# Expert tiles of 256 rows in place of 128 in a sorted mixture-of-experts stage

## The chip, the cores and the metric

One Trainium2 chip, one core of it. The metric is the device time of one execution in microseconds (us), from the first to the last instruction with what lies around them. The kernel is one program with eight stages of a small transformer; the change touches one of them, the routed feed-forward network of layer 0.

## What is computed

A chain of four layers on x, 64 sequences of 128 tokens of width 128 (8192 tokens). Each layer adds a cross-attention and then a feed-forward part, both of the layer-normed x. The part that matters here is the first feed-forward part, a top-2 mixture of 8 experts (the shapes and the way the kernel computes it):

```python
# x: 8192 tokens x 128, E = 8 experts, W1: (8, 128, 512), W2: (8, 512, 128)
x = x + L0_ffn(layernorm(x))
# L0_ffn: probabilities = softmax(x @ choice.T); the two best experts of each token;
# y[token] = sum over its two experts e of  p_e * silu(x[token] @ W1[e]) @ W2[e]
```

So 16,384 (token, expert) rows go through two products each. The number of rows per expert is known only at run time.

## The kernel before

**Routing (`route`, in `experts`).** The kernel computes the experts' numbers of rows, gives every expert a run of whole tiles of 128 rows, and scatters the normalised tokens, with four more columns (probabilities, expert, token number), into the HBM tensor `sorted`, 128 scatters by GpSimd (line 1122). `TILES` = 136 tiles are enough for any outcome (16384/128 + 8). What is left over in a tile is blank. `expert_i` holds each tile's expert, `spare` where the blank rows' results go. In the attention stage before it, SyncE fills `sorted` with zeros, one part for each group of four sequences.

**Products (`grouped`).** The tiles are worked off in 34 quads of four (`over_quads`: two quads, a loop over 15 times two, two quads). The five engines run their own programs and meet by semaphores:

- SyncE loads the 512 rows of a quad (`load`, line 1159), two quads ahead at most: it waits until the quad's row numbers of two before are made (`rows_ready`).
- TensorE turns a quad's rows (`turn`, line 1181, 4 transposes into one bank of `XT`), and for each tile does `first` (line 1192, 12 matmuls of 128 columns: 4 chunks of the 512 hidden values, 3 products of float16 halves each) and `second` (line 1203, 12 matmuls of 128 columns). The weights lie at an address that hangs on the tile's expert, so TensorE's sequencer reads it into a register first (`expert`, line 1175), and works out addresses between the matmuls. The order is: `first` of tile i+1, then `second` of tile i; the turn of the next quad stands between the two in the first tile of a quad.
- ScalarE takes `XT` as float16 (`tokens`, line 1234), and for each tile does the silu (line 1239, 512 columns out of PSUM) and its float16 part (line 1242).
- VectorE makes the low halves (line 1260), weighs the result (line 1295), and makes weights and row numbers for the next quad (`tails`, lines 1274 to 1283).
- GpSimd scatters each tile's 128 result rows into `chosen` (line 1325), from where `merge` adds them to x.

`H` (hidden values) and `Y` (results) are two PSUM banks each, used in turn. `apart` only raises a counter. The order on each engine is the order of the code; nothing plans it.

## Time and profile before

| | |
|---|---|
| median of 3 runs | 2609.57 us (2607.14 to 2611.49) |
| the profiled execution | 2605.22 us, its span 2602.8 us |
| granted TensorE clock, mean | 0.883 of 2.4 GHz |
| scatter into `sorted` | 472 to 637 us |
| expert products (`grouped`) | 642 to 1111 us |

The profile was taken in one execution of its own. PE is TensorE's matmuls, PEld its weight loads, PEldq what its sequencer does itself; DVE is VectorE, ACT ScalarE, POOL GpSimd, SP SyncE. In a row, "idle before <-X" is the idle time of the engine ahead of these instructions and what ended it; "issue" means that nothing the profile shows was waited for. Engines that are not the bottleneck may idle at no cost.

### The profile page before, as it was taken

The numbers are of one execution on the slowest core, as the hardware profiler recorded it, in microseconds if no ns is written. First come the engines' busy times: TensorE is split into PE (matmuls) and PEld (weight loads), VectorE is DVE, ScalarE is ACT, GpSimd is POOL, SyncE is SP. The second block draws the span as 40 slices with busy tenths as digits, with TensorE's granted clock in tenths as the row PEclk, the third lists the DMA queues.
The fourth block names the chain that finished last, engine by engine and source line by source line (L and its number), as shares of the span: only waits on it lengthen the run. The fifth ranks groups of instructions, "written<-read, shape, count | busy, mean of one in ns | idle before, by whom it ended". The sixth has DMA issues, their size and how long they took to land. (4 is left out here: it accounts for less than half of the span.)

```text
span 2602.8 us, 82103 instructions
## 1 busy us (share of the span) xinstructions
PE 1826.2 (70%) x29541; PEld 1381.9 (53%) x29542; DVE 1490.0 (57%) x3229; ACT 1253.2 (48%) x1901; POOL 921.5 (35%) x981
## 2 busy tenths in 40 slices
PE   2899997000766666719999454588888676999976
PEld 1677766000555555506777322366666564777754
DVE  5677764500333333356777788455555485677778
ACT  1677663000443333306666347455555463677742
POOL 2333320575232322353443022333233154433415
PEclk9999995555999999958999775699999897999989
DMA  5232231111111111241111000011111000111101
GB/s 211 73 83 73 74 83 33 38 54 54 36 40 40 38 39 39 94 139 59 63 59 52 15 0 0 32 50 42 42 50 50 2 0 16 63 49 62 57 19 52
DMA packets 128478, 135.22 MB, mean 52 GB/s; under 512 B 15152, under 2 KB 115504, under 8 KB 127024
## 3 DMA queue, kind: packets, MB, share of 16 engines
q1 hardware_dynamic: 119856, 115.11, 14.1%
q0 software_dynamic: 8448, 17.58, 2.0%
q8 instruction: 134, 2.20, 0.4%
q14 instruction: 40, 0.33, 0.0%
HBM read 36.68 MB, written 30.95 MB: 26 GB/s over the span
## 5 line engine op out<-in xcount | busy, mean ns | idle before, releaser
L704 DVE TENSOR_REDUCE att_top<-bank 128x8 bf16<-128x960 f32 x512 | 591.0, 1154 | 452.9 <-PE bank L421 259.9
L648 ACT ACTIVATE att_probs<-bank 120x1024 f32<-120x1024 f32 x384 | 393.5, 1025 | 296.5 <-PE bank L482 296.5
L482 PE MATMUL bank<-neg_ident,att_top 128*128 128x128 bf16 x4096 | 322.5, 222 | 1.2 <-issue 1.2
L496 PE MATMUL bank<-att_probs,att_v_pad 120*32 120x128 f32 x8192 | 279.0, 277 | 1.0 <-ACT att_probs L648 1.0
L818 POOL CAST att_k_part<-att_k_full 128x480 f16<-128x480 f32 x64 | 37.3, 583 | 652.5 <-ACT att_k_full L624 458.7
L482 PEld LDWEIGHTS bank<-neg_ident,att_top 128*128 128x128 bf16 x4096 | 233.8, 99 | 55.4 <-issue 3.9
L1325 POOL DMA_INDIRECT chosen<-moe_out,moe_to_row x136 | 139.9, 1029 | 333.6 <-DVE moe_out L1295 317.7
L1260 DVE SCALAR_TENSOR_TENSOR moe_h_part<-moe_hid,moe_h_part 128x512 f16<-128x512 f32 x136 | 94.4, 694 | 285.4 <-ACT moe_h_part L1242 285.1
L1192 PE MATMUL bank<-moe_x_part,moe_w_part 128*128 128x128 f16 x1632 | 155.1, 232 | 135.5 <-issue 114.6
L496 PEld LDWEIGHTS bank<-att_probs,att_v_pad 120*32 120x32 f32 x8192 | 209.8, 110 | 40.3 <-issue 32.9
L421 PE MATMUL bank<-att_k_stack,att_q_stack 32*128 32x120 f16 x4096 | 199.4, 216 | 37.0 <-DVE att_top L704 19.5
L421 PEld LDWEIGHTS bank<-att_k_stack,att_q_stack 32*128 32x128 f16 x4096 | 116.0, 93 | 205.4 <-issue 197.9
L428 PE MATMUL bank<-att_q_stack,att_k_stack 32*128 32x128 f16 x4096 | 206.5, 217 | 18.6 <-ACT att_probs L646 7.0
L1192 PEld LDWEIGHTS bank<-moe_x_part,moe_w_part 128*128 x1632 | 117.6, 100 | 176.9 <-issue 158.8
L646 ACT ACTIVATE att_probs<-bank,bias,keep 120x1024 f32<-120x1024 f32 x128 | 154.2, 1205 | 95.3 <-PE bank L482 95.3
L1234 ACT ACTIVATE moe_x_part<-bank 128x512 f16<-128x512 f32 x34 | 20.3, 597 | 298.8 <-PE bank L1181 298.8
L1122 POOL DMA_INDIRECT sorted<-rows_out,route_index x128 | 124.1, 969 | 110.4 <-DVE route_index L1079 68.8
L1239 ACT ACTIVATE moe_hid<-bank 128x512 f32<-128x512 f32 x136 | 81.0, 596 | 163.0 <-PE bank L1192 163.0
L1181 PE MATMUL bank<-ident,moe_rows 128*128 128x128 f32 x136 | 25.3, 317 | 185.0 <-DMA moe_rows<-sorted 184.9
L1203 PE MATMUL bank<-moe_w_part,moe_h_part 128*128 x1632 | 146.7, 222 | 10.0 <-DVE moe_h_part L1260 4.3
L428 PEld LDWEIGHTS bank<-att_q_stack,att_k_stack 32*128 32x128 f16 x4096 | 127.7, 93 | 38.4 <-issue 33.6
L1203 PEld LDWEIGHTS bank<-moe_w_part,moe_h_part 128*128 128x128 f16 x1632 | 118.6, 99 | 32.6 <-issue 11.4
(282 smaller groups left out, 3688.6 us busy)
## 6 DMA issues: line engine op xcount, KB each, us to landing
att_q_stack<-att_q_part SPq DMA_DIRECT2D x256, 128.0 KB, 2.1
att_k_stack<-att_k_part SPq DMA_DIRECT2D x256, 120.0 KB, 2.1
sorted<-blank SPq DMA_DIRECT2D x16, 561.0 KB, 5.7
moe_rows<-sorted SPq DMA_DIRECT2D x34, 264.0 KB, 3.0
merge_y<-chosen SPq DMA_DIRECT2D x32, 256.0 KB, 3.6
rows_out<-in_ctx SPq DMA_DIRECT2D x4, 1920.0 KB, 16.0
x_res<-in_x SPq DMA_DIRECT2D x4, 1024.0 KB, 9.0
out<-x_res SPq DMA_DIRECT2D x16, 256.0 KB, 2.0
```

The costliest lines, as they stand in the source:

```text
L421: return t.matmul(S[:, gg, j * TK:(j + 1) * TK], q_stack[par][rows, j, b * P:(b + 1) * P], k_stack[par][rows, j, b * TK:(b + 1) * TK], sta ...
L428: t.matmul(T[:, gg, j * P:(j + 1) * P], k_stack[par][rows, j, b * TK:b * TK + P], q_stack[par][rows, j, b * P:(b + 1) * P], start=j == 0, ...
L482: last = t.matmul(T[:, gg, j * P:(j + 1) * P], top[u % 2][:, gg, j:j + 1].to_broadcast([P, P]), C.neg_ident[:], start=False, stop=j == PAR ...
L496: last = t.matmul(WEIGHED[32 * j:32 * j + 32, half * P:(half + 1) * P], v_pad[par][0:TK, 8 * b + PART * half + j, gg, :], probs[(2 * b + h ...
L646: last = a.activation(o, i, ACT.Exp, bias=C.bias0[0:TK, batch(n, b)], scale=C.keep0[0:TK, batch(n, b)])
L648: last = a.activation(o, i, ACT.Exp, scale=LIFT ** -2)
L704: v.tensor_reduce(top[u % 2][:], S[:, :, 0:GK].rearrange("p g (j k) -> p g j k", j=PART), AX.X, ALU.max)\
L1122: g.indirect_dma_start(C.sorted[:, :], bass.IndirectOffsetOnAxis(index[k][:, b:b + 1], 0), C.rows_out[:, b, :], None)\
L1192: last = t.matmul(H[i % 2][:, c * P:(c + 1) * P], C.w1_part[:, bass.ds(e * (2 * FC * P) + (w * FC + c) * P, P)], x_part[par][:, x, i * P:( ...
L1203: last = t.matmul(Y[i % 2][:, 0:D], h_part[i % 2][:, h, c, :], C.w2_part[:, bass.ds(e * (2 * FC * D) + (w * FC + c) * D, D)], start=c == 0 ...
L1260: return v.scalar_tensor_tensor(out=out, in0=full, scalar=lift, in1=hi, op0=ALU.mult, op1=ALU.subtract)
L1325: nc.gpsimd.indirect_dma_start(C.chosen[:, :], bass.IndirectOffsetOnAxis(to_row[par][:, i:i + 1], 0), out[i][:], None)\
```

## The change

A tile is now 256 rows (`WIDE`), so that 72 of them always suffice (16384/256 + 8), in 36 pairs of two. A pair has the 512 rows of a quad, so loads, turns and `tokens` keep their size. Per wide tile there is one register read where two tiles had two; `first` is 12 matmuls of 256 columns, into two PSUM banks; silu, float16 part and low half are one instruction of 1024 columns each; `second` is 24 matmuls of 128 columns, a side of 128 rows after the other; the two sides are weighed and scattered apart as before. `sorted` grows from 17,408 to 18,432 rows. `XT` has 2 banks, `H` 2 of two banks, `Y` 2.

```diff
-TILES = 136
-QUADS = TILES // 4
+TILES = 72
+WIDE = 2 * P
+PAIRS = TILES // 2
...
-        XT, H, Y = C.bank[0:2], C.bank[2:4], C.bank[4:6]
+        XT, H, Y = C.bank[0:2], [C.psum[:, 2:4, :], C.psum[:, 4:6, :]], C.bank[6:8]
+        H = [b.rearrange("p a f -> p (a f)") for b in H]
...
                     for c in range(FC):
                         for k, (w, x) in enumerate(((0, 0), (0, 1), (1, 0))):
...
+                            last = t.matmul(H[i][:, c * WIDE:(c + 1) * WIDE], C.w1_part[:, bass.ds(e * (2 * FC * P) + (w * FC + c) * P, P)],
+                                            x_part[par][:, x, i * WIDE:(i + 1) * WIDE], start=c % 2 == 0 and k == 0, stop=c % 2 == 1 and k == 2)
...
+                    for side in range(2):
+                        for c in range(FC):
+                            for k, (h, w) in enumerate(((0, 0), (0, 1), (1, 0))):
+                                last = t.matmul(Y[i][:, side * D:(side + 1) * D], h_part[i][:, h, c, side * P:(side + 1) * P],
...
-                def quad(q, par, h, is_first, last_quad):
-                    now = expert(q * 4)
-                    for i in range(4):
-                        if i < 3:
-                            ahead = expert(q * 4 + i + 1)
-                            first(q, i + 1, par, ahead)
-                        elif not last_quad:
-                            ahead = expert(q * 4 + 4)
-                            first(q + 1, 0, 1 - par, ahead)
-                        if i == 0 and not last_quad:
-                            turn(q + 1, 1 - par, h + par)
-                        second(q, i, now)
-                        now = ahead
+                def pair(q, par, h, is_first, last_pair):
+                    now, ahead = expert(q * 2), expert(q * 2 + 1)
+                    first(q, 1, par, ahead)
+                    if not last_pair:
+                        turn(q + 1, 1 - par, h + par)
+                    second(q, 0, now)
+                    if not last_pair:
+                        first(q + 1, 0, 1 - par, expert(q * 2 + 2))
+                    second(q, 1, ahead)
...
+                def pair(q, par, h, is_first, last_pair):
+                    hidden_values(q, 0)
+                    if not last_pair:
+                        tokens(q + 1, 1 - par)
+                    hidden_values(q, 1)
```

On TensorE's instruction stream, before, inside the loop, from the last matmuls of one tile's `second` (L1203) to the first of the next `first` (L1192); ISA and REGISTER_ALU are address arithmetic of the sequencer, TENSOR_LOAD is the register read:

```order
L1203 REGISTER_ALU
L1203 MATMUL bank<-moe_w_part,moe_h_part 128x128 x2
L1203 REGISTER_ALU
L1203 MATMUL bank<-moe_w_part,moe_h_part 128x128
L1203 REGISTER_ALU
L1203 MATMUL bank<-moe_w_part,moe_h_part 128x128 x2
L1175 ISA
L1175 TENSOR_LOAD moe_expert_i
L1175 ISA x2
L1192 ISA
L1192 MATMUL bank<-moe_x_part,moe_w_part 128x128 x2
```

The same after, at the head of the loop, where the second products have line 1207, the register read 1178 and the first products 1195:

```order
L1207 MATMUL bank<-moe_w_part,moe_h_part 128x128
L1207 REGISTER_ALU
L1207 MATMUL bank<-moe_w_part,moe_h_part 128x128 x14
L903 UNCONDITIONAL_BRANCH
L903 ISA
L1178 TENSOR_LOAD moe_expert_i
L1178 ISA x3
L1178 TENSOR_LOAD moe_expert_i
L1178 ISA x2
L1195 ISA
L1195 MATMUL bank<-moe_x_part,moe_w_part 128x256 x2
```

The 12 matmuls of a tile's second side now stand without arithmetic between them (x14 with the last two of the first side), two reads follow each other at the head of a pair as they did at the head of a quad, and the first products have 256 columns.

ScalarE, the first quad before (L1239 silu, L1242 its float16 part, L1234 `tokens` of the next quad):

```order
L1239 ACTIVATE moe_hid<-bank 128x512
L1242 ACTIVATE moe_h_part<-moe_hid 128x512
L1234 ACTIVATE moe_x_part<-bank 128x512
L1239 ACTIVATE moe_hid<-bank 128x512
L1242 ACTIVATE moe_h_part<-moe_hid 128x512
L1239 ACTIVATE moe_hid<-bank 128x512
L1242 ACTIVATE moe_h_part<-moe_hid 128x512
L1239 ACTIVATE moe_hid<-bank 128x512
L1242 ACTIVATE moe_h_part<-moe_hid 128x512
```

And after, the first pair:

```order
L1239 ACTIVATE moe_hid<-bank 128x1024
L1242 ACTIVATE moe_h_part<-moe_hid 128x1024
L1234 ACTIVATE moe_x_part<-bank 128x512
L1239 ACTIVATE moe_hid<-bank 128x1024
L1242 ACTIVATE moe_h_part<-moe_hid 128x1024
```

`tokens` of the next pair stands, as before, behind the first tile's two activations; behind it comes one wide tile's pair of activations, where three narrow tiles' came.

VectorE, the second quad before (L1260 low halves, L1295 weighing):

```order
L1260 SCALAR_TENSOR_TENSOR moe_h_part<-moe_hid,moe_h_part 128x512
L1260 SCALAR_TENSOR_TENSOR moe_x_part<-bank,moe_x_part 128x512
L1295 TENSOR_SCALAR moe_out<-bank,moe_weight 128x128
L1260 SCALAR_TENSOR_TENSOR moe_h_part<-moe_hid,moe_h_part 128x512
L1295 TENSOR_SCALAR moe_out<-bank,moe_weight 128x128
L1260 SCALAR_TENSOR_TENSOR moe_h_part<-moe_hid,moe_h_part 128x512
L1295 TENSOR_SCALAR moe_out<-bank,moe_weight 128x128
L1260 SCALAR_TENSOR_TENSOR moe_h_part<-moe_hid,moe_h_part 128x512
L1295 TENSOR_SCALAR moe_out<-bank,moe_weight 128x128
```

And the second pair after:

```order
L1260 SCALAR_TENSOR_TENSOR moe_x_part<-bank,moe_x_part 128x512
L1260 SCALAR_TENSOR_TENSOR moe_h_part<-moe_hid,moe_h_part 128x1024
L1300 TENSOR_SCALAR moe_out<-bank,moe_weight 128x128 x2
L1260 SCALAR_TENSOR_TENSOR moe_h_part<-moe_hid,moe_h_part 128x1024
L1300 TENSOR_SCALAR moe_out<-bank,moe_weight 128x128 x2
```

The low half of the next rows (`moe_x_part`) now stands ahead of the low half of the pair's second tile; before, it stood behind that of the quad's second tile.

## Rows read from the trace of the kernel before

**Rows 1.** The stages by windows: span, busy us and count of each engine, clock, DMA.

```profile
500.00:640.00 140.00, 0.00 (x0) 0.00 (x0) 0.00 (x0) 0.00 (x0) 102.51 (x108) 0.50 0.16 52
656.00:1100.00 444.00, 303.67 (x3264) 239.87 (x3263) 163.62 (x459) 175.18 (x293) 135.81 (x132) 0.97 0.16 47
```

**Rows 2.** Who waited for whom between 656 and 1100 us: total, times, longest.

```profile
PE bank L1192 <- issue: 112.5, 99, 2.0
PE bank L1192 <- ACT moe_hid L1239: 18.8, 26, 0.8
PE bank L1203 <- DVE moe_h_part L1260: 4.1, 7, 0.6
```

**Rows 3.** Timeline, one quad at full clock: start, us, engine, instructions.

```profile
704.12 1.13 PE L1192 MATMUL bank<-moe_x_part,moe_w_part 128*128 128x128 f16 x12 [1.91 <-issue]
...
705.26 0.63 PE L1181 MATMUL bank<-ident,moe_rows 128*128 128x128 f32 x4
705.72 1.09 PE L1203 MATMUL bank<-moe_w_part,moe_h_part 128*128 x12
705.92 0.60 ACT L1234 ACTIVATE moe_x_part<-bank 128x512 f16<-128x512 f32 x1 [3.44 <-PE bank L1181]
706.42 0.59 ACT L1239 ACTIVATE moe_hid<-bank 128x512 f32<-128x512 f32 x1
707.04 0.63 ACT L1242 ACTIVATE moe_h_part<-moe_hid 128x512 f16<-128x512 f32 x1
...
714.87 1.07 PE L1203 MATMUL bank<-moe_w_part,moe_h_part 128*128 x12
...
717.48 0.72 PE L1192 MATMUL bank<-moe_x_part,moe_w_part 128*128 128x128 f16 x7 [1.53 <-issue]
```

**Rows 4.** Line 1175 between 656 and 1100 us: ns min/median/max.

```profile
L1175 PEldq TENSOR_LOAD <-moe_expert_i x164: 297/306/451, 655.9 to 1097.7; - x164
```

**Rows 5.** Timeline, the head of a quad at half clock, and a run without arithmetic.

```profile
758.16 1.46 PE L1192 MATMUL bank<-moe_x_part,moe_w_part 128*128 128x128 f16 x12 [1.95 <-issue]
...
760.26 1.23 PE L1203 MATMUL bank<-moe_w_part,moe_h_part 128*128 x12
761.58 1.10 PE L1192 MATMUL bank<-moe_x_part,moe_w_part 128*128 128x128 f16 x12
...
300.68 0.62 PE L482 MATMUL bank<-neg_ident,att_top 128*128 128x128 bf16 x8
```

**Rows 6.** Groups by shape, whole span: count, busy us, mean ns.

```profile
L648 ACT ACTIVATE att_probs<-bank 120x1024 f32<-120x1024 f32 x384 | 393.5, 1025 | 296.5 <-PE bank L482 296.5
L646 ACT ACTIVATE att_probs<-bank,bias,keep 120x1024 f32<-120x1024 f32 x128 | 154.2, 1205 | 95.3 <-PE bank L482 95.3
...
L1242 ACT ACTIVATE moe_h_part<-moe_hid 128x512 f16<-128x512 f32 x136 | 85.6, 629 | 4.3
L1239 ACT ACTIVATE moe_hid<-bank 128x512 f32<-128x512 f32 x136 | 81.0, 596 | 163.0 <-PE bank L1192 163.0
L1260 DVE SCALAR_TENSOR_TENSOR moe_h_part<-moe_hid,moe_h_part 128x512 f16<-128x512 f32 x136 | 94.4, 694 | 285.4 <-ACT moe_h_part L1242 285.1
```

**Rows 7.** Timeline, start and end of the stage.

```profile
652.27 0.60 ACT L1234 ACTIVATE moe_x_part<-bank 128x512 f16<-128x512 f32 x1 [2.04 <-PE bank L1181]
...
1107.29 0.69 DVE L1260 SCALAR_TENSOR_TENSOR moe_h_part<-moe_hid,moe_h_part 128x512 f16<-128x512 f32 x1 [2.06 <-ACT moe_h_part L1242]
...
1108.26 1.07 PE L1203 MATMUL bank<-moe_w_part,moe_h_part 128*128 x12 [1.18 <-DVE moe_out L1295]
...
1109.37 0.35 DVE L1295 TENSOR_SCALAR moe_out<-bank,moe_weight 128x128 f32<-128x128 f32 x1 [1.13 <-PE bank L1203]
```

**Rows 8.** Line 1234, all instructions: ns, first and last start, shape.

```profile
L1234 ACT ACTIVATE moe_x_part<-bank x34: 597/597/598, 645.9 to 1087.6; 128x512 f16<-128x512 f32 x34
```

**Rows 9.** Line 1325, all instructions: ns, first and last start.

```profile
L1325 POOL DMA_INDIRECT chosen<-moe_out,moe_to_row x136: 952/957/1467, 656.4 to 1110.5; - x136
```

**Rows 10.** Line 1159, the loads of 512 rows, from issue to landing.

```profile
DMA to landing us min/median/max: 2.8/3.0/3.2
```

More of the change, by code:

```diff
@@ L918, in experts @@
         C.expert_i = sb("expert_i", [P, TILES], I32)
[L919 removed]
+        C.spare = sb("spare", [P, 2 * TILES])
         route(nc, C, A)
@@ L1160, in load, with pair @@
                         .then_inc(loaded[par], 16)
-                def quad(q, par, h, first, last_quad):
+                def pair(q, par, h, first, last_pair):
                     load(q, par, h)
-                over_quads(sp, quad)
+                over_pairs(sp, pair)
                 for k in range(2):
@@ L1232, in tokens @@
                     act.wait_ge(xT_psum, q + 1)
-                    wait(act, hidden, 4 * (q - 1))
+                    wait(act, hidden, 2 * (q - 1))
                     a.activation(x_part[par][:, 0, :], XT[par][:, :], ACT.Copy, scale=X_LIFT).then_inc(x_hi, 1)
                 def hidden_values(q, i):
-                    act.wait_ge(hidden, 4 * q + i + 1)
-                    wait(act, h_split, 4 * q + i - 1)
-                    a.activation(hid[i % 2][:], H[i % 2][:, :], ACT.Silu, scale=1.0 / (X_LIFT * W_LIFT)).then_inc(silus, 1)
-                    act.wait_ge(silus, 4 * q + i + 1)
-                    wait(act, y_ready, 4 * q + i - 1)
-                    a.activation(h_part[i % 2][:, 0, :, :].rearrange("p c s -> p (c s)"), hid[i % 2][:], ACT.Copy, scale=H_LIFT)\
+                    act.wait_ge(hidden, 2 * q + i + 1)
+                    wait(act, h_split, 2 * q + i - 1)
+                    a.activation(hid[i][:], H[i], ACT.Silu, scale=1.0 / (X_LIFT * W_LIFT)).then_inc(silus, 1)
+                    act.wait_ge(silus, 2 * q + i + 1)
+                    wait(act, y_ready, 2 * q + i - 1)
+                    a.activation(h_part[i][:, 0, :, :].rearrange("p c s -> p (c s)"), hid[i][:], ACT.Copy, scale=H_LIFT)\
                         .then_inc(h_hi, 1)
                 tokens(0, 0)
-                def quad(q, par, h, is_first, last_quad):
-                    for i in range(4):
-                        hidden_values(q, i)
-                        if i == 0 and not last_quad:
-                            tokens(q + 1, 1 - par)
-                over_quads(act, quad)
+                def pair(q, par, h, is_first, last_pair):
[3 more added lines that the diff above has]
+                    hidden_values(q, 1)
+                over_pairs(act, pair)
             @block.vector
@@ L1285, in split_hidden @@
                 def split_hidden(q, i):
-                    dve.wait_ge(h_hi, 4 * q + i + 1)
-                    low(h_part[i % 2][:, 1, :, :].rearrange("p c s -> p (c s)"), hid[i % 2][:], H_LIFT,
-                        h_part[i % 2][:, 0, :, :].rearrange("p c s -> p (c s)")).then_inc(h_split, 1)
+                    dve.wait_ge(h_hi, 2 * q + i + 1)
+                    low(h_part[i][:, 1, :, :].rearrange("p c s -> p (c s)"), hid[i][:], H_LIFT,
+                        h_part[i][:, 0, :, :].rearrange("p c s -> p (c s)")).then_inc(h_split, 1)
                 def weigh(q, i, par):
-                    dve.wait_ge(y_ready, 4 * q + i + 1)
+                    dve.wait_ge(y_ready, 2 * q + i + 1)
                     if i == 0:
                         dve.wait_ge(weights_ready, q + 1)
-                    wait(dve, stored[i], 16 * q)
-                    v.tensor_scalar(out[i][:], Y[i % 2][:, 0:D], weight[par][:, i, :], 1.0 / (H_LIFT * W_LIFT), ALU.mult, ALU.mult)\
-                        .then_inc(y_read, 1)
+                    for side in range(2):
+                        k = 2 * i + side
+                        wait(dve, stored[k], 16 * q)
+                        if side == 0:
+                            apart(dve, C)
+                        v.tensor_scalar(out[k][:], Y[i][:, side * D:(side + 1) * D], weight[par][:, k, :], 1.0 / (H_LIFT * W_LIFT),
+                                        ALU.mult, ALU.mult).then_inc(y_read, 1)
                 split_tokens(0, 0)
@@ L1300, in _, with pair @@
                 split_hidden(0, 0)
[L1302 to L1311 removed]
+                def pair(q, par, h, is_first, last_pair):
+                    if not last_pair:
+                        split_tokens(q + 1, 1 - par)
+                    split_hidden(q, 1)
+                    weigh(q, 0, par)
+                    if not last_pair:
+                        split_hidden(q + 1, 0)
+                    weigh(q, 1, par)
+                    if not last_pair:
                         tails(q + 1, 1 - par, h + par)
[L1314 removed]
+                over_pairs(dve, pair)
             @block.gpsimd
             def _(pool):
[L1319 removed]
+                def pair(q, par, h, is_first, last_pair):
                     pool.wait_ge(rows_ready, q + 1)
@@ L1326, in quad @@
                             .then_inc(stored[i], 16)
-                over_quads(pool, quad)
+                over_pairs(pool, pair)
                 for i in range(4):
-                    pool.wait_ge(stored[i], 16 * QUADS)
+                    pool.wait_ge(stored[i], 16 * PAIRS)
 def merge(nc, C):
```

64 lines of the change are left out of this document (24 added, 40 removed).

## The prediction

> **What bounds the kernel now.** I read the windows first, to see which stage the change is in and which engine works there. In the expert stage TensorE is busy for 304 of 444 us, VectorE and ScalarE for under 180, GpSimd for 136, and the clock is at 0.97 of full [rows 1]. No engine is full, so the next view is who waited for whom. The first products (line 1192) waited 112.5 us with the releaser "issue", that is for nothing on another engine, and only 18.8 us for ScalarE; the second products (line 1203) waited 4.1 us for VectorE [rows 2]. So TensorE is held by its own sequencer. The timeline of one quad shows how. One tile's 12 matmuls of 128 columns take 1.13 or 1.07 us [rows 3]; less the 0.22 us that the last of them lasts, 0.85 to 0.91 us lie between the first start and the last. Eight matmuls without address arithmetic take 0.62 us, (0.62 - 0.22) / 7 = 0.057 us each [rows 5]; eleven such steps would be 0.63. The rest is arithmetic between the matmuls. Then comes the register read: between the end of line 1203 (714.87 + 1.07 = 715.94) and the next line 1192 (717.48) TensorE stands for 1.53 us, and for 1.91 us where the loop's branch is passed too [rows 3]. Both gaps hold two reads of 0.31 us each with their own arithmetic and checks [rows 4]; gaps with one read are about half as long (112.5 / 99 = 1.14 on the average of both kinds [rows 2]). I take 0.76 us for a read with what belongs to it, half of 1.53. A quad has five reads, 3.8 us.
>
> The period of a quad: `tokens` starts at 652.27 in the first quad [rows 7] and last at 1087.6, the 34th time [rows 8]; (1087.6 - 652.27) / 32 = 13.60 us. From the first `tokens` (645.9) to the last scatter's start (1110.5) [rows 8, 9] are 464.6 us: 6.4 ahead of the first full period, 32 periods, 22.9 behind.
>
> **The change, for one pair.** It has 512 rows as a quad. TensorE's sequencer gets: 3 reads for 5 (-1.5 us), two `first` with arithmetic for four, and two `second` whose second side has none. I follow one pair from the first matmul of `first` of its second tile, t = 0.
>
> 1. 12 matmuls of 256 columns. No row has that width in float16. Twice 0.057 less the part that doesn't grow bounds it from above at 0.114; at half clock 128 columns take (1.46 - 0.31) / 11 = 0.105 us [rows 5], the same array time. I take 0.107: the sequencer's 0.08 each lies under it. 1.28 us.
> 2. The turn of the next pair, then `tokens`: ScalarE starts 0.66 us after the turn's first matmul (705.26 to 705.92 [rows 3]): t = 1.94.
> 3. ScalarE is in order, so the silu of the second tile comes after `tokens`, 0.50 later (705.92 to 706.42): 2.44. Its 1024 columns out of PSUM: 1.025 us by the nearest row, an exp of 120 x 1024, and at most 1.205, the one with bias and scale by partition [rows 6]. 3.47.
> 4. Float16 part: 0.629 for 512 [rows 6]; the slope of the rows out of PSUM, (1.025 - 0.596) / 512, gives 1.06 for 1024, twice the row 1.26. I take 1.08, with 0.03 ahead of it: 4.58.
> 5. Low half on VectorE: 0.694 for 512 [rows 6]; no wider row of this kind. By step 4's ratio (1.08 / 0.629) it is 1.19, at most twice the row, 1.39; I take 1.23, nearer the first since fixed parts are paid once there too. It starts 0.03 later: 5.84. TensorE takes it up after 0.28 (1107.98 to 1108.26 [rows 7]): `second` starts at 6.12.
> 6. What TensorE did meanwhile: turn to 1.74, `second` of the first tile to about 3.1, one read, `first` of the next pair from about 3.8 to 5.1. It has nothing more; it now **waits about 1.0 us for VectorE**, a wait that hardly exists today.
> 7. `second`: first side 0.85 to its last start, second side 12 x 0.056 = 0.67: last start at 7.64.
> 8. Two reads, every other time with a branch: from the last start to the next first matmul 1.53 + 0.22 = 1.75 and 1.91 + 0.22 = 2.13, mean 1.94: 9.58. But the second side leaves the sequencer free to run ahead: at half clock, where the array is slower than the sequencer, line 1192 follows at 761.58 on a line 1203 that ends at 760.26 + 1.23 = 761.49, its read wholly hidden [rows 5]. Here up to the second side's 0.67 us can be hidden; I take 0.28.
>
> So **the period is 9.3 us**, between 8.9 (all of 0.67 hidden) and 10.1 (nothing hidden, 0.18 + 0.18 + 0.16 us more in steps 3 to 5).
>
> At step 7 two prices can be weighed. The row says 0.057 us for a matmul with its weight load. The Trainium skill, "TensorE: Matmul & The Clock Gate", section "Back-to-back issue gap", gives about 81 ns for such a pair at 128 columns in a sustained stream. By the skill's figure the second side would take 12 x 0.024 = 0.3 us more and the sum below would end 10 us later.
>
> On the other engines nothing fills up. ScalarE has 2 x (1.03 + 1.08) + 0.6 = 4.8 us a pair; VectorE 0.7 + 2 x 1.23 + four weighings of 0.35 [rows 7] and the small steps, under 6; GpSimd four scatters of 1.03 (135.8 / 132 [rows 1]), 4.1; all under 9.3. VectorE's low half for the next pair's first tile ends at about 8.8 and is needed a turn later at 11. The loads have a loop of their own, see the rivals.
>
> **Start, end and what lies outside.** Start: two wide `first` at half clock stand ahead of the second turn, 12 x 0.105 = 1.26 us more each, of which a hidden read gives back 0.6: 8.3 for 6.4. End, from the last `tokens` (t = 1.94): next `first` at 9.3, its last start 10.5, silu to 11.8, float16 part to 12.9, low half to 14.1, `second` 14.4 to 15.9, weighings to 16.9, and of the last two scatters, 0.96 each [rows 9] and by my estimate 1.3 apart, the second starts at 17.85: 15.9 us. The stage is 8.3 + 34 x 9.3 + 15.9 = **340.4 us for 464.6: -124.2**. That more rows are worked off (36 x 512 for 34 x 512, +5.9%) is in the 34 periods (a pair more on each side).
>
> Routing: VectorE's steps over the tiles get shorter, but the stage ends with GpSimd's scatters; from 500 to 640 us VectorE does nothing at all [rows 1], so zero, and if those scatters were not there it would be 1 or 2 us of gain. The zeros for `sorted` are 6% more bytes behind each group's own transfers in the attention stage, on a queue that moves little; zero. The table, the barriers and all other stages stay.
>
> The profiled execution took 2605.2 us; 2605.2 - 124.2 = 2481.0. The median of the three runs is 4.4 us above it, so I forecast **2485 us** for a median.
>
> **Rivals.**
>
> - *A, as worked out*: period 8.9 to 9.6, so 2472 to 2496 us (each 0.1 us of period is 3.4 us). 0.56.
> - *B, the wide chain is dearer*: steps 3 to 5 cost nearer twice the narrow instruction, or some handover adds to them, and nothing of the reads is hidden: period 9.6 to 10.3, 2496 to 2520. For it: steps 3 to 5 are on the path now, with no slack. Against: fixed parts are paid once. 0.25.
> - *C, the chain doesn't bind*: step 6's wait isn't there, since chain and sequencer overlap better than I think. Then the period is that of TensorE alone, 9.3 - 1.0 = 8.3: 2451 us. Against: ScalarE and VectorE work in order. 0.08. A page's rule bears on the same step: the Trainium skill, "Perfetto Trace Analysis", section "Optimizing Scalar/DVE Operations", says that where these engines aren't saturated but cause bubbles on others, breaking instructions up may get work done sooner. By that rule the 1024-column instructions are a loss in themselves, and narrow ones would end near C.
> - *D, the clock*: the waits of 1.0 and 1.6 us in each period leave TensorE at half clock for good. At half clock the columns before `tokens` cost 1.28 + 0.43 more, `second` 24 x 0.105 = 2.5 for 1.5, less 0.3 better hidden: period 11.8, 2605.2 - 464.6 + 10 + 34 x 11.8 + 18 = 2570, with the 4.4 about 2574. For it: the clock falls now at the head of some quads, after a stand of 1.95 us [rows 5]. Against: it stays at 0.97 with stands of that length [rows 1], and each period now has more columns in less time. 0.07. The Trainium skill, "TensorE: Matmul & The Clock Gate", section "A second HAM failure mode: psum-queue depth-cycling", tells of a kernel whose small idles between groups of matmuls made the clock swing.
> - *E, slower*: the loads bind. A load waits for the row numbers made two pairs before, so two periods must hold: the turn, the way to `tails` at the pair's end (about 8.7 us together), and the load. At 9.3 the load has 18.6 - 8.7 = 9.9 us; it takes 3.0 [rows 10] at a DMA share of 0.16 [rows 1]. The kernel gets slower only from a period of (464.6 - 24.2) / 34 = 12.95 us on, a load of 17.2 us. If the period stayed at 13.6, the two pairs more would give 2631. 0.03, and 0.01 for a result in between that can't be told from no change.
>
> **Numbers.** 2485 us. A and most of B hold 8 in 10: 2470 to 2515, where the low end takes in a little of C. Runs of this kernel agree to about 0.1 or 0.2%, so 0.2% is what can be told. Faster by over 0.2% is A to D, 0.96; within it 0.01; slower 0.03.
>
> **What would show it.** In the profile after: last `tokens` minus the second one over 34 is 9.3; silu, float16 part and low half at 1.03, 1.08 and 1.23 us; line 1207 now waits for the low half about 1 us in every pair, 35 us in all, where it was 4.1; the "issue" wait of line 1195 falls from 112.5 to about 36 x 2 us; matmuls of 256 columns 0.107 apart; the last scatter starts near 986 us. Wrong if the period is over 9.6 (then steps 3 to 5 or 8 tell which), if the clock in the stage is under 0.9, or if the turn waits for a load.

## The result, and the profile after

The changed kernel takes a median of **2449.6 us** (2445.5 to 2454.7, 4 runs), the kernel before 2608.6 us (2607.1 to 2611.5, 4 runs): a ratio of 0.939, interval 0.937 to 0.941. The forecast was 2485 us with a range of 2470 to 2515, so the direction was right and the time lies 20 us below the range's low end. The profiled execution took 2452.5 us (span 2450.4) for 2605.2 before, 152.8 us less.

Where the 152 us of span went, stage by stage:

| stretch | before | after | difference | forecast |
|---|---|---|---|---|
| the expert stage, first `tokens` to last scatter | 464.6 | 328.4 | -136.2 | -124.2 |
| third attention, from the last product ahead of it to the first start behind it | 420.3 | 397.7 | **-22.6** | 0 |
| from the last scatter on: `merge` and the second attention | 349.7 | 352.0 | +2.3 | 0 |
| all that stands behind the third attention | 543.0 | 546.1 | +3.1 | 0 |
| the rest | | | +1 | 0 |

The forecast for this execution was 2605.2 - 124.2 = 2481.0; the stage ended 12 us better, and 22.6 us came from a stage that the change doesn't touch.

**The expert stage.** All instructions of a line in the kernel after: count, ns min/median/max, first and last start, shape. They answer to [rows 6, 8, 9].

```profile
L1234 ACT ACTIVATE moe_x_part<-bank x36: 597/597/598, 646.2 to 957.9; 128x512 f16<-128x512 f32 x36
L1239 ACT ACTIVATE moe_hid<-bank x72: 1017/1024/1026, 650.6 to 966.1; 128x1024 f32<-128x1024 f32 x72
L1242 ACT ACTIVATE moe_h_part<-moe_hid x72: 1056/1057/1057, 651.7 to 967.1; 128x1024 f16<-128x1024 f32 x72
L1260 DVE SCALAR_TENSOR_TENSOR moe_h_part<-moe_hid,moe_h_part x72: 1224/1225/1227, 652.7 to 968.2; 128x1024 f16<-128x1024 f32 x72
L1329 POOL DMA_INDIRECT chosen<-moe_out,moe_to_row x144: 952/959/1942, 658.7 to 974.6; - x144
```

The second `tokens` starts at 653.7 and the last, 34 pairs later, at 957.9: the period is 304.2 / 34 = **8.95 us** (forecast 9.3). The last scatter starts at 974.6 us (forecast 986). The three wide instructions take 1.024, 1.057 and 1.225 us. The windows of the kernel after, with the columns of [rows 1]: the clock doesn't fall once from 656 to 960 us, and TensorE is busy for 224 of 304 us.

```profile
656.00:960.00 304.00, 223.84 (x2591) 190.33 (x2590) 163.16 (x408) 157.95 (x171) 144.63 (x136) 1.00 0.24 71
```

Who waited for whom between 656 and 970 us (total us, times, longest), to be held against [rows 2]:

```profile
PE bank L1195 <- issue: 38.4, 35, 1.4
PE bank L1207 <- DVE moe_out L1300: 33.0, 35, 2.1
PE bank L1195 <- ACT moe_hid L1239: 12.2, 34, 0.4
```

The wait for the sequencer fell from 112.5 to 38.4 us, and the wait for VectorE ahead of the second products rose from 4.1 to 33.0. The longest single wait, 2.1, stands at the stage's end; in the periods it is 0.9 a pair. The view names the weighing (L1300) as its releaser. The timeline of one pair shows that it can't be that: at 809.68, when L1207 starts, the weighings begun at 809.32 still run, while the low half ended at 808.18 + 1.23 = 809.41, 0.27 us earlier, the handover of [rows 7].

```profile
800.95 1.74 PE L1207 MATMUL bank<-moe_w_part,moe_h_part 128*128 x24 [0.91 <-DVE moe_out L1300]
...
803.59 1.48 PE L1195 MATMUL bank<-moe_x_part,moe_w_part 128*128 128x256 f16 x12 [0.90 <-issue]
804.91 0.60 PE L1184 MATMUL bank<-ident,moe_rows 128*128 128x128 f32 x4
805.34 1.57 PE L1207 MATMUL bank<-moe_w_part,moe_h_part 128*128 x24
805.54 0.60 ACT L1234 ACTIVATE moe_x_part<-bank 128x512 f16<-128x512 f32 x1 [3.27 <-PE bank L1184]
806.04 1.02 ACT L1239 ACTIVATE moe_hid<-bank 128x1024 f32<-128x1024 f32 x1
807.09 1.06 ACT L1242 ACTIVATE moe_h_part<-moe_hid 128x1024 f16<-128x1024 f32 x1
807.32 1.48 PE L1195 MATMUL bank<-moe_x_part,moe_w_part 128*128 128x256 f16 x12 [0.41 <-ACT moe_hid L1239]
808.18 1.23 DVE L1260 SCALAR_TENSOR_TENSOR moe_h_part<-moe_hid,moe_h_part 128x1024 f16<-128x1024 f32 x1 [1.31 <-ACT moe_h_part L1242]
809.32 0.60 DVE L1300 TENSOR_SCALAR moe_out<-bank,moe_weight 128x128 f32<-128x128 f32 x2
809.68 1.73 PE L1207 MATMUL bank<-moe_w_part,moe_h_part 128*128 x24 [0.88 <-DVE moe_out L1300]
```

With t = 0 at 803.59 the forecast's steps can be read off: `tokens` at 1.95 (forecast 1.94), silu 2.45 (2.44), float16 part 3.50 (3.47), low half 4.59 (4.58), its end 5.82 (5.84), `second` 6.09 (6.12). The first products' matmuls lie (1.48 - 0.27) / 11 = 0.110 us apart (0.107). What differs comes behind: from the start of `second` to the next first products lie 803.59 - 800.95 = 2.64 us where no branch stands between; step 7 and 8 make 1.52 + 1.75 - 0.28 = 2.99.

**The third attention.** The three largest waits of TensorE with the releaser "issue", in the kernel before (1639.4 to 2059.7 us), and then in the kernel after (1506.5 to 1904.2 us):

```profile
PE bank L445 <- issue: 23.0, 30, 1.3
PE bank L421 <- issue: 13.9, 5, 3.0
PE bank L453 <- issue: 11.7, 16, 1.1
```

```profile
PE bank L421 <- issue: 14.4, 5, 3.2
PE bank L482 <- issue: 8.0, 16, 0.8
PE bank L509 <- issue: 2.5, 7, 0.6
```

L445 and L453 are small mask products (32 rows) that stand among the score products; L482 and L509 are products elsewhere in the same loop body. The 46 stalls, 34.7 us, at the mask products are gone, and 23 smaller ones, 10.5 us, stand at other lines. Their difference, 24.2 us, is the stage's 22.6 within 2. It is not the clock: the mean granted clock is 0.93 in this stretch before and 0.91 after. In the timeline of before, TensorE alone, one of them stands between two equal instructions, with no wait on another engine between them:

```profile
1783.96 0.21 PE L453 MATMUL bank<-neg_big,mask_less 32*128 32x128 bf16 x1
1784.93 0.21 PE L453 MATMUL bank<-neg_big,mask_less 32*128 32x128 bf16 x1 [0.76 <-issue]
```

Counting TensorE's instructions in program order (a matmul with its weight load as two), the stalls of over 0.35 us ahead of a weight load of this loop fall nearly all at these places. The fourth column is the remainder of the place after division by 256. Where the count begins is a matter of choice; what counts are the steps and the equal remainders.

```
        place   line  mod 256  times  us in total
before  14152   L445    72      4      3.7
before  14409   L445    73      5      4.1
before  14664   L445    72      6      5.6
before  14921   L453    73      6      4.8
before  15177   L453    73      6      5.5
before  15432   L445    72      6      5.6
after   13384   L545    72      3      2.0
after   14665   L482    73      4      2.9
after   14920   L482    72      6      4.1
```

Four stalls before (3.0 us) and four after (1.9) stand elsewhere. The steps are of 256 instructions or a multiple, with the same place within each, up to once in each of the loop's six turns. The instruction queue brings the code; its row for this stage (times, MB, share), before:

```profile
q8 instruction: 69, 1.13, 1.1%
```

That is 16.4 KB at a time, 69 times, after as before; if one transfer is one step, an instruction has 64 bytes. The change takes 543 instructions from TensorE's program, 2 x 256 + 31, so everything behind it lies 31 places further back within its block. The Trainium skill, "Runtime: NRT & Kernel Launch", section "Instruction fetch mechanics", says that instructions come in blocks of 256 and that crossing into the next is mostly hidden. The block size agrees; the cost does not: 29 stalls of the five fullest places before come to 25.6 us, about 0.9 us each, the ten of the two fullest after to 7.0.

### The profile page after: what moved, and what is told of

It is laid out like the page before. It is cut to its first block and busy times, and to the rows that moved or that the text cites. A ratio compares the mean times of both kernels' runs of the same rounds, so it can differ in the third digit from the quotient of the medians.

```text
span 2450.4 us, 79048 instructions
## 1 busy us (share of the span) xinstructions
PE 1752.5 (72%) x28877; PEld 1335.4 (54%) x28878; DVE 1489.7 (61%) x3185; ACT 1238.3 (51%) x1775; POOL 936.1 (38%) x989
## 5 line engine op out<-in xcount | busy, mean ns | idle before, releaser
L482 PE MATMUL bank<-neg_ident,att_top 128*128 128x128 bf16 x4096 | 327.7, 223 | 8.3 <-issue 8.0
L482 PEld LDWEIGHTS bank<-neg_ident,att_top 128*128 128x128 bf16 x4096 | 235.8, 99 | 65.0 <-issue 13.6
L1329 POOL DMA_INDIRECT chosen<-moe_out,moe_to_row x144 | 152.5, 1059 | 184.7 <-DVE moe_out L1300 152.4
L1234 ACT ACTIVATE moe_x_part<-bank 128x512 f16<-128x512 f32 x36 | 21.5, 597 | 308.4 <-PE bank L1184 308.4
L1260 DVE SCALAR_TENSOR_TENSOR moe_x_part<-bank,moe_x_part 128x512 f16<-128x512 f32 x36 | 24.9, 691 | 210.0 <-ACT moe_x_part L1234 210.0
L428 PEld LDWEIGHTS bank<-att_q_stack,att_k_stack 32*128 32x128 f16 x4096 | 127.6, 93 | 38.4 <-issue 33.5
L1195 PE MATMUL bank<-moe_x_part,moe_w_part 128*128 128x256 f16 x864 | 109.0, 277 | 52.3 <-issue 38.4
L1207 PE MATMUL bank<-moe_w_part,moe_h_part 128*128 x1728 | 121.0, 219 | 33.9 <-DVE moe_out L1300 33.0
L1260 DVE SCALAR_TENSOR_TENSOR moe_h_part<-moe_hid,moe_h_part 128x1024 f16<-128x1024 f32 x72 | 88.2, 1225 | 92.3 <-ACT moe_h_part L1242 92.3
L1207 PEld LDWEIGHTS bank<-moe_w_part,moe_h_part 128*128 128x128 f16 x1728 | 108.1, 97 | 48.2 <-issue 43.4
L654 ACT ACTIVATE att_sums_out<-bank 128x256 f32<-128x256 f32 x256 | 98.4, 384 | 60.6 <-PE bank L496 57.6
```

Of the source, the lines that this page charges most:

```text
L428: t.matmul(T[:, gg, j * P:(j + 1) * P], k_stack[par][rows, j, b * TK:b * TK + P], q_stack[par][rows, j, b * P:(b + 1) * P], start=j == 0, ...
L482: last = t.matmul(T[:, gg, j * P:(j + 1) * P], top[u % 2][:, gg, j:j + 1].to_broadcast([P, P]), C.neg_ident[:], start=False, stop=j == PAR ...
L1195: last = t.matmul(H[i][:, c * WIDE:(c + 1) * WIDE], C.w1_part[:, bass.ds(e * (2 * FC * P) + (w * FC + c) * P, P)], x_part[par][:, x, i * W ...
L1207: last = t.matmul(Y[i][:, side * D:(side + 1) * D], h_part[i][:, h, c, side * P:(side + 1) * P], C.w2_part[:, bass.ds(e * (2 * FC * D) + ( ...
L1260: return v.scalar_tensor_tensor(out=out, in0=full, scalar=lift, in1=hi, op0=ALU.mult, op1=ALU.subtract)
L1329: nc.gpsimd.indirect_dma_start(C.chosen[:, :], bass.IndirectOffsetOnAxis(to_row[par][:, i:i + 1], 0), out[i][:], None)\
```

## The experiments

The account from the two profiles: the stage itself gained 136 us by steps 1 to 7 and a better hidden step 8, and the other 22.6 us hang on the place of TensorE's code. The rival for the 22.6 us: something in the data or the state that the changed stage leaves behind. All ratios are against the kernel before on the same chip.

| kernel | median us | ratio, interval | expert stage | period | third attention |
|---|---|---|---|---|---|
| before | 2608.6 | | 464.6 | 13.60 | 420.3 |
| after | 2449.6 | 0.939, 0.937 to 0.941 | 328.4 | 8.95 | 397.7 |
| a_pad541 | 2523.4 | 0.969, 0.967 to 0.970 | 328.4 | 8.95 | 420.3 |
| a_pad29 | 2475.9 | 0.951, 0.948 to 0.954 | 328.5 | 8.95 | 420.7 |
| b_pad223 | 2582.6 | 0.991, 0.989 to 0.993 | 467.2 | 13.68 | 392.4 |
| a_early | 2421.3 | 0.929, 0.928 to 0.931 | 303.4 | 8.18 | 395.4 |
| a_inter | 2442.2 | 0.937, 0.934 to 0.939 | 326.2 | 8.92 | 391.3 |
| a_half | 2433.2 | 0.934, 0.931 to 0.936 | 317.9 | 8.66 | 391.7 |
| a_first128 | 2474.4 | 0.949, 0.946 to 0.951 | 329.4 | 9.01 | 416.5 |
| a_share | 2463.4 | 0.944, 0.942 to 0.946 | 319.4 | 8.70 | 417.7 |
| a_head | 2510.4 | 0.962, 0.960 to 0.964 | 362.7 | 9.93 | 420.7 |
| a_early_fit58 | 2389.6 | 0.916, 0.914 to 0.918 | 302.8 | 8.18 | 363.6 |
| a_early_fit85 | 2391.3 | 0.917, 0.915 to 0.918 | 302.6 | 8.18 | 363.9 |
| a_best | 2368.8 | 0.908, 0.906 to 0.910 | 280.3 | 7.54 | 361.6 |

(One of the three executions of a_share took 6159 us, for a reason that isn't known; the ratio is of the other two.)

### The place of the code: a_pad541, a_pad29, b_pad223

Counter increments on TensorE in `merge`, where it has no work, move all later code and nothing else. 541 with the two branches that the block brings are the whole 543; 29 with them are the 31; the third shifts the kernel *before* by 225, which has nearly the effect of taking away 31.

```diff
+            @block.tensor
+            def _(pe):
+                for _i in range(541):      # 29; 223 in the kernel before
+                    apart(pe, C)
```

Expected of a_pad541:

> The changed kernel with 541 counter increments on TensorE in the merge stage, where it idles; with two branches that the added program brings, that is as many TensorE instructions as the change removed (543), so every later TensorE instruction stands at its old place in the code. Nothing else changes. Theory P (code place): the 22.5 us that the third attention (from the last instruction of the quantised feed-forward part to the tree's first) lost between the two profiles hang on where TensorE's code lies; with the old places it takes 420 us again, TensorE waits about 35 us with releaser issue ahead of lines 445 and 453, and the total is 2449.6 + 22 + up to 15 for the increments. Rival Q: the 22.5 us come from something else that the change left behind (addresses, the state of the chip, the other engines' code); the third attention stays at 398 us.

Of a_pad29:

> As a_pad541, with 29 increments and two branches: 31 instructions, 543 less twice 256. Theory P1: only the place within a block of 16384 bytes (256 instructions of 64) matters, the size of each instruction transfer in the trace; then the third attention takes 420 us here too, total 2472. Theory P2: a longer measure matters, not the place in the block; then it stays near 398 and the total near 2450.

Of b_pad223:

> The kernel before (tiles of 128 rows) with 223 increments and two branches on TensorE in the merge stage: 225, which with 543 is three times 256, so that later code lies as in the changed kernel within its block. P1: the third attention falls from 420 to 398 us and the total from 2608.6 to 2587 or, if the increments aren't hidden, 2595. P2 or Q: 420 and 2608 or above.

Measured: the third attention takes 420.3 us with 541 and 420.7 with 29, the 420.3 of before to within 0.4; and 392.4 in the kernel before once it is shifted. The expert stage doesn't move in the first two. The third attention's waits, a_pad29 first, then b_pad223:

```profile
PE bank L453 <- issue: 20.4, 32, 1.1
PE bank L421 <- issue: 13.2, 5, 2.7
PE bank L445 <- issue: 12.8, 19, 1.3
```

```profile
PE bank L509 <- issue: 6.6, 13, 0.7
PE bank L482 <- issue: 3.0, 10, 0.5
```

The stalls return to the mask products with the place, and leave them with it, whichever expert stage ran before, and 29 increments do what 541 do, so only the place within a block matters. So the code's place is shown to be what the third attention gained by, and the rival falls. The size holds within some 6 us: kernels with the very same TensorE code differ by that (below). Why a stall costs more at the mask products than at L482 was only argued: VectorE waits for the scores that the masks complete. The 541 increments cost 44 us in `merge` themselves (395.7 us for `merge` and the second attention, for 352.0), so a_pad29 is the clean one of the two.

### The sequencer at a pair's end: a_inter, a_head

Step 8 let 0.28 us of the two reads be hidden under the second side, and the profile shows about 0.63. a_inter makes the sides the innermost loop, so that no run of 12 matmuls without arithmetic stands ahead of the reads.

```diff
-                    for side in range(2):
-                        for c in range(FC):
-                            for k, (h, w) in enumerate(((0, 0), (0, 1), (1, 0))):
+                    for c in range(FC):
+                        for k, (h, w) in enumerate(((0, 0), (0, 1), (1, 0))):
+                            for side in range(2):
```

> The changed kernel with the two sides of a wide tile's second products taken in turn matmul by matmul (side innermost) instead of one side after the other; the same 24 matmuls and 8 address steps. My account of the period: the address steps all stand in the first side, so that the sequencer is through with a tile 0.6 us before the array and the register reads begin under the second side. Here the steps are spread over the whole tile: second products 0.1 us shorter, but the reads no longer hidden; the period rises from 8.95 to 9.3 or 9.4, the stage by 12 to 15 us. Rival: the reads were hidden by something else (the queue ahead of the array), and the period stays at 8.95 or falls to 8.85. The code has the same length, so the third attention stays at 398 us either way.

That expectation failed: the period is 8.92, not 9.3 or more. From the start of `second` to the next first products lie 802.04 - 799.48 = 2.56 us, a little less than with the sides apart:

```profile
799.48 1.50 PE L1207 MATMUL bank<-moe_w_part,moe_h_part 128*128 x24 [0.94 <-DVE moe_out L1300]
...
802.04 1.48 PE L1195 MATMUL bank<-moe_x_part,moe_w_part 128*128 128x256 f16 x12 [1.06 <-issue]
```

So the place of the address steps within `second` doesn't matter. When the sequencer reads stands in the traces (ns min/median/max, first and last start of the two reads): after, a_inter, and the kernel before at 714.87:

```profile
L1178 PEldq TENSOR_LOAD <-moe_expert_i x2: 301/302/302, 801.9 to 802.7; - x2
```

```profile
L1178 PEldq TENSOR_LOAD <-moe_expert_i x2: 298/299/300, 800.4 to 801.1; - x2
```

```profile
L1175 PEldq TENSOR_LOAD <-moe_expert_i x2: 302/306/310, 715.8 to 716.6; - x2
```

From the start of `second` to the first read it is 0.9 to 1.0 us in all three (800.95 to 801.9, 799.48 to 800.4, 714.87 to 715.8), and from the first read to the next first products 1.6 to 1.7 us (to 803.59, 802.04 and 717.48). So it is a sum of the sequencer's work alone: the address steps of one `second`, as many in a narrow one as in a wide one, then the two reads. The array needs 24 x 0.056 = 1.34 us for the 24 matmuls of a wide one; the sequencer is through its steps before that, and begins the reads while the array still works, where in the kernel before it began them with the last matmul.

a_head adds a third read at the head of a pair, to price one:

```diff
                     now, ahead = expert(q * 2), expert(q * 2 + 1)
+                    ahead = expert(q * 2 + 1)
```

> The changed kernel with one register read more at the head of each pair, whose value takes the place of the same value. If the sequencer's time from the second products to the next first products sets the period, the read adds its whole 0.76 us: period 9.7, stage 356 us. If part of it is hidden under the second side, as I had assumed for the two reads that are there, it adds less: with 0.3 hidden, period 9.4, stage 344.

A head of a pair without a branch, to be held against the 0.90 at 803.59 in the kernel after:

```profile
802.41 1.48 PE L1195 MATMUL bank<-moe_x_part,moe_w_part 128*128 128x256 f16 x12 [1.55 <-issue]
```

Where the clock stays up, the period alternates between 9.38 and 9.88 us in place of 8.73 and 9.22: +0.65 us a read, where I had taken 0.76. The other ten of the 34 take 10.4 to 11.5 us. In the stage the clock fell to half (1.2 GHz) ten times, and its mean is 0.95 for 1.00 from 656 us on; these periods make the mean 9.93, above both values that were expected. One of the falls, at 793.7 us, came after TensorE had stood for 2.04 us at the head of a pair. So the forecast's rival D, which had the clock fall at such waits, is near: one read more brings it back in part. The added read itself is not hidden at all in the undisturbed periods: it stands behind the chain, on the path.

### The widths: a_half, a_first128, a_share

a_half makes silu, float16 part and low half two instructions of 512 columns each; VectorE starts on the first half while ScalarE does the second. a_first128 makes the first products 24 of 128 columns. a_share does both, so that only the shared reads and address steps of the change are left.

```diff
-                    a.activation(hid[i][:], H[i], ACT.Silu, scale=1.0 / (X_LIFT * W_LIFT)).then_inc(silus, 1)
+                    n = FC * WIDE // 2
+                    for s in range(2):
+                        done = a.activation(hid[i][:, s * n:(s + 1) * n], H[i][:, s * n:(s + 1) * n], ACT.Silu, scale=1.0 / (X_LIFT * W_LIFT))
...
                         for k, (w, x) in enumerate(((0, 0), (0, 1), (1, 0))):
+                            for side in range(2):
```

> The changed kernel with silu, float16 part and low half as two instructions of 512 columns each instead of one of 1024 (one part of the change undone; TensorE's program is the same). In a row: two silus 1.19, two float16 parts 1.26 with the first low half beside the second of them, one low half 0.69 behind: 3.2 us for the 3.4 of the wide ones. If the chain of the wide activations sets the period, it stays within 0.1 to 0.2 of 8.95, on the shorter side, stage 0 to 7 us less. Rival (the wide activations are where the gain is, since fixed costs are paid once): period 9.3 or more, stage 12 us longer.

> The changed kernel with the first products as 24 matmuls of 128 columns, two with each weight tile's address, instead of 12 of 256 (another part undone). The array needs 24 x 0.056 = 1.34 us for 1.28, and the 8 address steps are still hidden: period 8.95 to 9.1, stage 0 to 5 us longer. Rival (wide matmuls are where the gain is): each matmul costs the sequencer its 0.08, period 9.9, stage 33 us longer. The code is 288 instructions longer, 32 more than 256, so by the places found so far the third attention goes back to 420 us.

> The changed kernel with every width undone at once: first products as 24 matmuls of 128 columns, silu, float16 part and low half as two instructions of 512 columns each. What is left of the change is that two groups of 128 rows share one register read and one set of address steps. Theory (the gain is in what the sequencer has to do per row): period 8.7, stage about 320 us, no longer than the changed kernel's 328. Rival (the widths bring a good part of the 136 us): stage 345 us or more. Its code is 288 instructions longer than the changed kernel's, so the third attention takes 416 to 420 us again.

A pair of a_half in the timeline:

```profile
800.20 1.08 ACT L1241 ACTIVATE moe_hid<-bank 128x512 f32<-128x512 f32 x2
801.31 1.15 ACT L1246 ACTIVATE moe_h_part<-moe_hid 128x512 f16<-128x512 f32 x2
801.97 1.29 DVE L1264 SCALAR_TENSOR_TENSOR moe_h_part<-moe_hid,moe_h_part 128x512 f16<-128x512 f32 x2 [0.95 <-ACT moe_h_part L1246]
```

The chain from the silu's start to the low half's end is 801.97 + 1.29 - 800.20 = 3.06 us, with wide instructions 809.41 - 806.04 = 3.37. Each half costs a little more, and the overlap of the two engines gives back more than that: the stage is 10.5 us shorter. The wide instructions were a loss, as the Trainium skill's "Perfetto Trace Analysis", section "Optimizing Scalar/DVE Operations", has it for engines that aren't full but hold up another one: this trace agrees, with 0.3 us a period. The 256-column products are worth next to nothing (period 9.01 for 8.95), and a_share, with all widths undone, still has a period of 8.70 against the 13.60 of before. **What is left there, and so what the change gains by, is the sequencer's work for 512 rows: three reads for five and 32 address steps for 64.** By a_head's price two reads are 1.3 of the 4.9 us; the address steps' share was not tried by itself. A smaller part is the clock: seven of the 32 periods before took 14.2 us, the undisturbed ones of the same kind 13.7, since the clock had fallen; that is some 4 us of the 136, and after the change it doesn't fall.

a_first128 and a_share also bear on the first question: by my count their code is longer than after's by 32 beyond a multiple of 256, which puts the blocks back to where they lay before, and the third attention takes 416.5 and 417.7 us. a_half and a_inter add nothing to TensorE's code and have 391.7 and 391.3. a_head, whose six added reads put 18 instructions into TensorE's code by the trace, has 420.7, with 36 stalls at lines 445 and 453 again. So the kernels that still have the third attention's increments fall into two groups, 391 to 398 and 416 to 421 us, by place alone. What spreads the first group over 6 us is open: after and a_half have the same TensorE code, a granted clock of 0.91 and 0.93 in this stretch and TensorE busy for 340.4 and 335.4 us, but b_pad223 has 392.4 us at 0.91.

### What beats both: a_early, a_early_fit58, a_early_fit85, a_best

a_early puts the turn of the next rows ahead of the reads: TensorE transposes while its sequencer reads.

```diff
                 def pair(q, par, h, is_first, last_pair):
-                    now, ahead = expert(q * 2), expert(q * 2 + 1)
-                    first(q, 1, par, ahead)
                     if not last_pair:
                         turn(q + 1, 1 - par, h + par)
+                    now, ahead = expert(q * 2), expert(q * 2 + 1)
+                    first(q, 1, par, ahead)
```

> The changed kernel, with the turn of the next pair ahead of the pair's two register reads instead of behind its first products. My account of a period: turn, tokens, silu, float16 part and low half of the second tile in a row hold up the second products by 0.9 us. With the turn early, tokens run beside the first products and the silu starts 1.0 us sooner, and the turn itself (0.4 us) fills the gap of the reads: the period falls from 8.95 to about 8.0, 34 x 0.9 = 30 us, total 2420. If instead TensorE's sequencer alone sets the period and the wait is made up elsewhere, the period stays at 8.9 and the total at 2450.

Period 8.18 and 25 us less in the stage. The wait ahead of the second products all but goes, and what is left is the sequencer's; the waits of a_early from 656 to 940 us:

```profile
PE bank L1195 <- issue: 41.1, 67, 1.2
PE bank L1207 <- DVE moe_out L1300: 7.1, 32, 0.4
```

The next two take the counter increments off TensorE in the third attention (`apart` skipped where l is 2), on top of a_early; 58 increments in `merge`, 85 in the second kernel, set the place of the code.

> The version with the early turn, with the third attention's TensorE loop made shorter: its 60 counter increments, which do nothing for the result, left out, so that the loop's body is about 2018 instructions in place of about 2069, and 58 increments in the merge stage to begin it near the start of a block of 256. Theory: a body of more than 2048 instructions (8 blocks) is fetched anew in each of its 6 turns, one that lies in 8 blocks isn't; then the instruction transfers in the third attention fall from 68 to about 25, the stalls of 0.9 us at the block borders are gone, the third attention takes 380 to 390 us for 395, and the total is about 2410. Rival: the body's length doesn't matter, only where the borders fall: 68 transfers as before, and a time anywhere between 392 and 420.

> The version with the early turn and without TensorE's counter increments in the third attention, with 85 increments in the merge stage instead of 58: the third attention's code begins 27 instructions later, 34 behind a border of 256, as in the kernel before, so that the borders fall into the mask products (lines 445 and 453) again. The 364 us of the third attention there may come from the increments left out or from where the borders lie. If the borders still matter: 380 to 390 us here. If it was the increments alone: 364 to 368. Transfers of instructions stay at 68 in both.

The third attention falls from 395.4 to 363.6 us. That is below what either theory expected. The first of the two, that a shorter loop body is held and no longer fetched, fell: there are 68 instruction transfers, for 69 with the increments. 27 places further on it is 363.9, so at the two places tried the place doesn't matter. The mask products stall no more; the one large "issue" wait left is that of the first score product of a turn (line 425 here, 421 before):

```profile
q8 instruction: 68, 1.11, 1.4%
```

```profile
PE bank L425 <- issue: 11.8, 5, 2.7
```

It may be that without the increments TensorE has the slack to hide the borders; that was not tried by itself.

a_best takes a_early, a_half, the increments taken out, 68 increments in `merge`, and one read less in every second pair, by keeping the number read for the pair before:

```diff
-                    now, ahead = expert(q * 2), expert(q * 2 + 1)
+                    now = kept[0] if par else expert(q * 2)
+                    ahead = expert(q * 2 + 1)
...
+                        kept[0] = expert(q * 2 + 2)
+                        first(q + 1, 0, 1 - par, kept[0])
```

> The changed kernel with all that helped: the turn early, silu, float16 part and low half in halves of 512 columns, the third attention without TensorE's counter increments and at the better place, and the first tile's register read kept from the pair before in every second pair. Against the version before it (early turn, 8.18): no wait for VectorE any more (0.24 us a pair) and half a read less (0.38): period 7.6, stage 282 us, total 2370. If ScalarE's and VectorE's chain or GpSimd's scatters bind by now, the period stays near 8.0 and the total at 2385.

2368.8 us (2366.9 to 2369.8): 0.908 of before, and 81 us under after. The period is about 7.17 where one read stands at the head and 7.9 where two and the loop's branch do, 7.54 in the mean. The kept read was not tried by itself.

## Why the prediction missed

Two terms failed: a stage that was put at nothing gained 22.6 us, and step 8 of the period was mis-sized by 12 us of stage. The first alone takes the time out of the range (2485 - 22.6 = 2462), the second alone doesn't (2473).

- **The chain, steps 1 to 6: right.** Each start of the pair lies within 0.03 us of the working, with the instructions at 1.024, 1.057 and 1.225 us for 1.03, 1.08 and 1.23. Scaling from the nearest rows was enough.
- **The new wait: right**, 33.0 us in all for 35. Rival C, the chain that doesn't bind, has 2451 us, close to the time measured, but its mechanism isn't there: the wait is. The number was met by two other causes.
- **Step 7**: 24 matmuls in 1.74 us, as worked out (0.85 + 0.67 + 0.22). The 81 ns of the Trainium skill, "TensorE: Matmul & The Clock Gate", section "Back-to-back issue gap", would have made it 2.0 by an estimate; the measurement decides.
- **Step 8: mis-sized.** Of the two reads 0.63 us were hidden, not 0.28; that is 0.35 of the period, 34 x 0.35 = 12 us, the whole of the 12 us by which the stage came out shorter (start 7.5 for 8.3 and end 16.7 for 15.9 cancel). The bound of 8.9 for "all hidden" had it; my 0.28 was a guess inside the bounds, drawn from half clock. It should have been a sum of the sequencer's own work, eight address steps and two reads, against 24 matmuls on the array: 0.95 + 1.65 = 2.6 us from the start of `second` for the 2.99 of steps 7 and 8.
- **"The table, the barriers and all other stages stay": the step that failed.** Shorter code moved all later code within its 256-instruction blocks, and the third attention, untouched, got 22.6 us faster. With the place undone (a_pad29) the kernel takes 2475.9 us, inside the range. Without this step's failure the forecast would have been 9 us off (by the ratio, 0.951 of 2608.6 is 2480, 5 off).
- **Clock, loads, slower**: right to give them little. The clock stood at 1.00 in the stage, and the turn waited for no load. For the clock it was closer than it looks: a_head shows it falling with 0.65 us more of waiting a period.
- **The "issue" wait of line 1195** was forecast at about 72 us and is 38.4. 72 didn't follow from my own steps: 1.94 less the 0.28 hidden and the 0.22 of the last matmul is 1.44 a pair, 50 us, and step 8's 12 us less make 38.

## What to carry to other kernels

Where a stage waits for "issue", count the sequencer's work for a fixed amount of data (register reads, address steps, branches) and set it against the array's time: sharing it over more rows, and putting work that needs no register ahead of the read, gave more here than any width did. A wide instruction on an engine with nothing full is no gain in itself when the next engine waits for its whole result. When a change lengthens or shortens an engine's code, look at later stages too, and before crediting a few tens of microseconds to an idea, run the kernel once more with its code length put back.

## What the runs showed of the hardware

- Block borders in TensorE's code cost 0.7 to 0.9 us each in the third attention's loop (its body is some 2,070 instructions), nearly always at places 72 to 75 modulo 256 of this count, as long as the loop has its increments; 22 to 28 us of the kernel's time hang on where they fall (397.7 and 392.4 against 420.3).
- A register read on TensorE's sequencer takes 0.30 us and costs 0.65 us at the head of a pair with what belongs to it, the branch about 0.5 (9.22 - 8.73). The reads begin while the array still works off matmuls: at 801.9 us, where the last of 24 ends at 802.69.
- The clock stayed at full over periods with 0.9 and 1.4 us of standing at the head of a pair, and fell ten times in the stage with a read more (a_head).
- Counter increments aren't free: 541 of them on an otherwise idle TensorE made `merge` 44 us longer, and without those of its loop the third attention takes 363.6 us for 395.4.
- Two activations of 512 columns one behind the other take 1.08 us, not 2 x 0.597 = 1.19.
